# Cross attention: key transfers in thirds, kept token statistics, three buffers of exponentials, and sums ended by ScalarE and in other steps

### What does this kernel compute?

```python
def mha(q, k, v):                       # 16 heads of 8 channels
    scores = jnp.einsum('bqhd,bkhd->bhqk', qh, kh) / jnp.sqrt(jnp.asarray(d, q.dtype))
    attn = jax.nn.softmax(scores, axis=-1)
    out = jnp.einsum('bhqk,bkhd->bqhd', attn, vh)
    return out.reshape(B, Nq, C)
...
# cross0:
q = h @ q_w + q_b
kv = context @ kv_w + kv_b
k, v = jnp.split(kv, 2, axis=-1)
h = mha(q, k, v) @ cross_o_w + cross_o_b
...
# cross1:
q_c = _ln(x) @ W_qc + b_qc
kv_c = _ln(context) @ W_kvc + b_kvc       # LN_EPS = 1e-06
c_attn_w = jax.nn.softmax(jnp.einsum('bhqd,bhsd->bhqs', q_c, k_c) * scale, axis=-1)
c_attn_out = jnp.einsum('bhqs,bhsd->bhqd', c_attn_w, v_c)
...
# cross3, whose x_kv is the same context:
h = (x - mu) / jnp.sqrt(var + EPS)        # EPS = 1e-05
return (1.0 + scale)[:, None, :] * h + bias[:, None, :]
...
kv = (xkv @ Wkv + bkv).reshape(B, Lkv, 2, nh, dh)
scores = jnp.einsum('bqhd,bkhd->bhqk', q, k) / jnp.sqrt(jnp.float32(dh))
attn = jax.nn.softmax(scores, axis=-1)
out = jnp.einsum('bhqk,bkhd->bqhd', attn, v).reshape(B, Lq, H)
```

### Which lines change?

The key transfers are issued in thirds of the context (18 transfers for 6), the first two of them before this example's last scores are through, and GpSimd splits one third to its end before the next. The exponentials have three buffers, not four. cross1 keeps mean and variance of the context tokens in a tile for all examples, and cross3 (`measured`) takes them from there in place of computing them. The statistics of cross1 move to steps 6 to 13. The bank SUM is copied out by ScalarE at step 9; VectorE works on the copy (at steps 10 to 14 in cross0, 17 to 22 in the others), and ScalarE adds the bias with two instructions, at step 16 or 23. The turn of the maxima is at step 2 for cross1 and cross3.

```diff
@@ -91,0 +92 @@
+MV = keep("ctx_mean_var", [P, NB, CHUNKS, 2])
@@ -575 +575,0 @@
-NFIN = 6
@@ -577 +577 @@
-def finish_part(dve, link, o_read, bank, sel, den, b, bv, part):
+def finish_part(dve, link, raw, part):
@@ -580,4 +579,0 @@
-    half = bank[:, 0:NHALF * 2 * TOK].rearrange("p (u a q) -> p u a q", u=NHALF, a=2)
-    if part == 0:
-        link(dve.tensor_scalar(sel[:, :, :], half[:, :, 0, :], mask[:, 0:1], None, ALU.mult))
-        link(dve.scalar_tensor_tensor(sel[:, :, :], half[:, :, 1, :], mask[:, 1:2], sel[:, :, :], ALU.mult, ALU.add))
@@ -585 +581,5 @@
-        dve.sem_inc(o_read, 1)
+    both = raw[:, :].rearrange("p (u a q) -> p u a q", u=NHALF, a=2)
+    sel, den = both[:, :, 0, :], both[:, :, 1, :]
+    if part == 0:
+        link(dve.tensor_scalar(sel, sel, mask[:, 0:1], None, ALU.mult))
+        link(dve.scalar_tensor_tensor(sel, den, mask[:, 1:2], sel, ALU.mult, ALU.add))
@@ -587 +587 @@
-        link(dve.stream_shuffle(den[:, :, :], sel[:, :, :], DEN_ROWS))
+        link(dve.stream_shuffle(den, sel, DEN_ROWS))
@@ -589,3 +589 @@
-        link(dve.reciprocal(den[:, :, :], den[:, :, :]))
-    elif part == 3:
-        link(dve.tensor_tensor(sel[:, :, :], sel[:, :, :], den[:, :, :], ALU.mult))
+        link(dve.reciprocal(den, den))
@@ -593,3 +591 @@
-        c0 = COLS[bv][0]
-        link(dve.tensor_tensor(AT[:, :, bass.ds(b * TOK, TOK)], sel[:, :, :],
-                               C[:, c0:c0 + NHALF].rearrange("p (u o) -> p u o", o=1).to_broadcast([P, NHALF, TOK]), ALU.add))
+        link(dve.tensor_tensor(sel, sel, den, ALU.mult))
@@ -893 +889 @@
-def cross_attend(name, kv, bk, bv, nth, normed=False, eps=1e-6, modulated=False):
+def cross_attend(name, kv, bk, bv, nth, normed=False, eps=1e-6, modulated=False, measured=False):
@@ -915 +911 @@
-    NPACK = (MROWS + 2 * TERMS) * 16
+    NPACK = (MROWS + 4 * TERMS) * 16
@@ -919 +915 @@
-    PROBS = 4
+    PROBS = 3
@@ -923 +919 @@
-    TURN_AT = 1
+    TURN_AT = 2 if normed else 1
@@ -927,3 +923,7 @@
-    FINISH = {9: (0,), 10: (1,), 12: (2,), 14: (3, 4)}
-    STATS = {4: range(0, 2), 5: range(2, 4), 6: range(4, 6), 7: range(6, 8), 8: range(8, 12)}
-    AGGR = {10: range(0, 6), 11: range(6, 12)}
+    NFINISH = 5
+    FINISH = {17: (0,), 18: (1,), 21: (2,), 22: (3,)} if normed else {10: (0,), 11: (1,), 12: (2,), 14: (3,)}
+    SUMS_AT, BIAS_AT = LATE + 1, 23 if normed else 16
+    STATS = {} if measured else {6 + i: range(2 * i, 2 * i + 2) for i in range(CHUNKS // 2)}
+    AGGR = {} if measured else {12: range(0, 6), 13: range(6, 12)}
+    VAR_AT = 4 if measured else 13
@@ -973,2 +973 @@
-        sel = st.sb("own_head", [P, NHALF, TOK])
-        den = st.sb("denominators", [P, NHALF, TOK])
+        raw = st.sb("sums", [P, NHALF * 2 * TOK])
@@ -985,0 +985 @@
+        out_ready = st.sem("out_ready")
@@ -992 +991,0 @@
-            mv = st.sb("mean_var", [P, CHUNKS, 2])
@@ -1059 +1058,3 @@
-                        sp.wait_ge(score_ps, at(b * NU))
+                        for t in range(3):
+                            sp.wait_ge(score_ps, at(b * NU - 8 if t < 2 else b * NU))
@@ -1061 +1062,2 @@
-                            sp.wait_ge(kparts_ready, at(p * NKPART + (3, 9, 12)[K_PART[j]]))
+                                k = slice(t * TBLK, (t + 1) * TBLK)
+                                sp.wait_ge(kparts_ready, at(p * NKPART + 4 * t + (1, 3, 4)[K_PART[j]]))
@@ -1063 +1065 @@
-                            sp.dma_start(kx[rp][term_rows(j), :, :], kp[K_PART[j]][:, :]).then_inc(packed_in, 16)
+                                sp.dma_start(kx[rp][term_rows(j), :, k], kp[K_PART[j]][:, k]).then_inc(packed_in, 16)
@@ -1099 +1101 @@
-                    pool.tensor_tensor(mrstd[:, :], mv[:, :, 0], rstd[:, :], ALU.mult).then_inc(rstd_ready, 1)
+                    pool.tensor_tensor(mrstd[:, :], MV[:, t, :, 0], rstd[:, :], ALU.mult).then_inc(rstd_ready, 1)
@@ -1100,0 +1103,2 @@
+                    if measured:
+                        pool.wait_ge(ctx_in, loads_before + (t + 1) * NCTX)
@@ -1125 +1128,0 @@
-                        for k in ks:
@@ -1312,0 +1315,13 @@
+                    def sums_out():
+                        act.wait_ge(pv_done, at(b * NU))
+                        act.wait_ge(out_ready, at((b - 1) * NHALF))
+                        act.sem_inc(passed, 1)
+                        act.activation(raw[:, :], ps[:, SUM, 0:NHALF * 2 * TOK], ACT.Copy).then_inc(sums_read, 1)
+                    def biased():
+                        act.wait_ge(fin, at(b * NFINISH))
+                        act.sem_inc(passed, 1)
+                        for h in range(NHALF):
+                            act.activation(AT[:, h, bass.ds((b - 1) * TOK, TOK)], raw[:, 2 * h * TOK:(2 * h + 1) * TOK],
+                                           ACT.Identity, bias=col(bv, h)).then_inc(out_ready, 1)
@@ -1321,0 +1337,4 @@
+                        if prev and u == SUMS_AT:
+                            sums_out()
+                        if prev and u == BIAS_AT:
+                            biased()
@@ -1338 +1356,0 @@
-                            dve.wait_ge(xn_ready, at(t * 3))
@@ -1341,2 +1359,4 @@
-                        dve.bn_aggr(mv[:, c, :], stats[:, c, :]).then_inc(stats_done, 1)
-                    if u == max(AGGR):
+                        dve.bn_aggr(MV[:, t, c, :], stats[:, c, :]).then_inc(stats_done, 1)
+                    if u == VAR_AT:
+                        dve.wait_ge(xn_ready, at(t * 3))
+                        if not measured:
@@ -1344 +1364 @@
-                        dve.tensor_scalar(ve[:, :], mv[:, :, 1], eps, None, ALU.add).then_inc(var_ready, 1)
+                        dve.tensor_scalar(ve[:, :], MV[:, t, :, 1], eps, None, ALU.add).then_inc(var_ready, 1)
@@ -1374,4 +1394,4 @@
-                                dve.wait_ge(pv_done, at(b * NU))
-                                flink = Chain(dve, fin, b - 1, NFIN)
-                            finish_part(dve, flink, sums_read, ps[:, SUM, :], sel, den, b - 1, bv, part)
-                            assert part < 4 or flink.n == NFIN
+                                dve.wait_ge(sums_read, at(b))
+                                flink = Chain(dve, fin, b - 1, NFINISH)
+                            finish_part(dve, flink, raw, part)
+                            assert part < 3 or flink.n == NFINISH
@@ -1902 +1922 @@
-    lambda: cross_attend("cross3", "kv3", "bkc3", "bvc3", 2, normed=True, eps=1e-5, modulated=True),
+    lambda: cross_attend("cross3", "kv3", "bkc3", "bvc3", 2, normed=True, eps=1e-5, modulated=True, measured=True),
```

More of the change, by code:

```diff
@@ L1058, in period @@
                                     sp.wait_ge(ones_set, OPEN + p + 1)
-                                sp.wait_ge(score_ps, at(b * NU))
-                                for j in range(TERMS):
-                                    sp.wait_ge(kparts_ready, at(p * NKPART + (3, 9, 12)[K_PART[j]]))
-                                    sp.sem_inc(passed, 1)
-                                    sp.dma_start(kx[rp][term_rows(j), :, :], kp[K_PART[j]][:, :]).then_inc(packed_in, 16)
+                                for t in range(3):
+                                    sp.wait_ge(score_ps, at(b * NU - 8 if t < 2 else b * NU))
+                                    for j in range(TERMS):
+                                        k = slice(t * TBLK, (t + 1) * TBLK)
+                                        sp.wait_ge(kparts_ready, at(p * NKPART + 4 * t + (1, 3, 4)[K_PART[j]]))
+                                        sp.sem_inc(passed, 1)
+                                        sp.dma_start(kx[rp][term_rows(j), :, k], kp[K_PART[j]][:, k]).then_inc(packed_in, 16)
                             if soon and not normed:
@@ L1337, in statistics @@
                                 if c == 0:
-                                    dve.wait_ge(xn_ready, at(t * 3))
                                     dve.wait_ge(stats_done, at(t * 2 * CHUNKS + CHUNKS))
                                     dve.sem_inc(passed, 1)
-                                dve.bn_aggr(mv[:, c, :], stats[:, c, :]).then_inc(stats_done, 1)
-                            if u == max(AGGR):
-                                dve.wait_ge(stats_done, at((t + 1) * 2 * CHUNKS))
-                                dve.tensor_scalar(ve[:, :], mv[:, :, 1], eps, None, ALU.add).then_inc(var_ready, 1)
+                                dve.bn_aggr(MV[:, t, c, :], stats[:, c, :]).then_inc(stats_done, 1)
+                            if u == VAR_AT:
+                                dve.wait_ge(xn_ready, at(t * 3))
+                                if not measured:
+                                    dve.wait_ge(stats_done, at((t + 1) * 2 * CHUNKS))
+                                dve.tensor_scalar(ve[:, :], MV[:, t, :, 1], eps, None, ALU.add).then_inc(var_ready, 1)
                         def period(b, r, prev, now, nxt, prep, soon, load):
```

### What did one profiled run look like?

One profiled execution on the slowest core, in us unless ns is written; L12 is line 12 of the kernel. 1 busy time (PEld: TensorE's weight loads), 2 busy tenths in 40 slices (PEclk: granted clock), 3 DMA queues, 4 the chain that ended last, 5 costly groups with the idle time before them and its releaser, 6 DMA issues. The chain is left out here.

```text
span 5119.3 us, 164404 instructions
## 1 busy us (share of the span) xinstructions
PE 4290.9 (84%) x66734; PEld 2534.8 (50%) x66734; DVE 3840.5 (75%) x7190; ACT 3057.9 (60%) x6807; POOL 1919.2 (37%) x2298
## 2 busy tenths in 40 slices
PE   4769999999975758999999987687864999999997
PEld 3535555555533524555555543366542555555553
DVE  3878888888834867888988874443346898888885
ACT  1536777777742525777777773233432777777775
POOL 2233333333202236565655620000005565555650
PEclk7569999999986568999999998688976999999998
DMA  1224444444300214443444420255003344444431
GB/s 45 62 52 103 111 101 103 101 106 106 75 3 21 62 34 95 103 100 87 100 97 96 100 49 2 73 171 147 1 8 78 87 101 93 95 100 92 100 81 34
DMA packets 377236, 406.32 MB, mean 79 GB/s; under 512 B 111260, under 2 KB 293916, under 8 KB 376232
## 3 DMA queue, kind: packets, MB, share of 16 engines
q1 hardware_dynamic: 376488, 395.82, 33.8%
HBM read 131.28 MB, written 2.25 MB: 26 GB/s over the span
## 5 line engine op out<-in xcount | busy, mean ns | idle before, releaser
L1370 DVE TRANSPOSE_TENSOR_REDUCE cross_block_max<-cross_psum 128x25 f32<-128x800 f32 x2304 | 2267.2, 1004 | 395.6 <-PE cross_psum L1178 355.9
L1310 ACT ACTIVATE cross_prob<-cross_psum 128x400 f32<-128x400 f32 x4608 | 2065.4, 501 | 452.5 <-PE cross_psum L1222 280.3
L1234 PE MATMUL cross_psum<-cross_prob,cross_v_and_ones 128*32 128x200 f32 x18432 | 1276.8, 348 | 76.9 <-DVEq L585 68.2
L1178 PEld LDWEIGHTS cross_psum<-cross_q_packed,cross_k_packed 64*128 64x128 bf16 x18432 | 480.4, 95 | 918.9 <-DVE cross_block_max L1370 477.4
L1178 PE MATMUL cross_psum<-cross_q_packed,cross_k_packed 64*128 64x100 bf16 x18432 | 829.4, 209 | 125.0 <-DVE cross_block_max L1370 116.2
L1222 PE MATMUL cross_psum<-cross_q_packed,cross_k_packed 64*128 64x100 bf16 x18432 | 819.9, 206 | 56.2 <-ACT cross_prob L1310 33.5
L1124 POOL CAST cross_k_part<-cross_k_rest 128x512 bf16<-128x512 f32 x288 | 177.0, 615 | 1252.7 <-ACT cross_k_rest L1283 1252.2
L1222 PEld LDWEIGHTS cross_psum<-cross_q_packed,cross_k_packed 64*128 64x128 bf16 x18432 | 545.1, 94 | 172.7 <-ACT cross_prob L1310 78.4
L1234 PEld LDWEIGHTS cross_psum<-cross_prob,cross_v_and_ones 128*32 128x32 f32 x18432 | 367.4, 108 | 277.7 <-DVEq L585 77.6
L1201 PE MATMUL cross_psum<-cross_ctx_channels,weights 128*128 128x512 f32 x576 | 343.9, 682 | 35.0 <-DMA cross_ctx_channels<-in_ctx_t 18.7
L1126 POOL TENSOR_TENSOR cross_k_rest<-cross_k_rest,cross_k_part 128x512 f32<-128x512 f32 x288 | 333.9, 1159 | 51.9 <-POOL cross_k_part L1127 34.5
(11 more groups left out here) (210 smaller groups left out, 4922.4 us busy)
## 6 DMA issues: line engine op xcount, KB each, us to landing
cross_k_packed<-cross_k_part SPq DMA_DIRECT2D x576, 384.0 KB
cross_ctx_tokens<-in_ctx_n SPq DMA_DIRECT2D x64, 704.0 KB, 4.6
attend_ctx_channels<-in_ctx_t SPq DMA_DIRECT2D x32, 722.0 KB, 8.3
cross_ctx_channels<-in_ctx_t SPq DMA_DIRECT2D x32, 704.0 KB, 5.3
attend_ctx_tokens<-in_ctx_n SPq DMA_DIRECT2D x32, 665.5 KB
cross_q_packed<-cross_q_part SPq DMA_DIRECT2D x576, 25.0 KB
self_q_packed<-self_q_part SPq DMA_DIRECT2D x96, 100.0 KB
self_k_packed<-self_k_part SPq DMA_DIRECT2D x96, 100.0 KB
```

Source lines behind the costliest of these rows:

```text
L1178: mm = pe.matmul(flat[:, o:o + TOK], kx[rn][rows, pr, k0:k0 + P], qx[rn][rows, pr, :], start=True, stop=True, tile_position=(a * SLOT, 0))
L1234: mm = pe.matmul(ps[32 * j:32 * j + 32, SUM, half_ * 2 * TOK:(half_ + 1) * 2 * TOK], v[rv][:, c0:c0 + 32], prob[:, k % PROBS, :, j * TOK:( ...
L1310: act.activation(prob[:, k % PROBS, a, :], ps[:, bank_of("S", u, a, r), 0:GT], ACT.Exp, scale=ISQ).then_inc(prob_ready, 1)
L1370: dve.tensor_reduce(bmax[:, u, :], flat[:, base:base + 2 * GT].rearrange("p (k i) -> p k i", i=32), AX.X, ALU.max, apply_transpose=True).t ...
```

### How fast was the old version?

| what | number |
|---|---|
| median of 3 runs | 5116.03 us |
| profiled execution, its own time / its span | 5121.11 us / 5119.3 us |
| PE, DVE, ACT, POOL busy in the span | 84%, 75%, 60%, 37% |
| cross0, 800 to 1050 us: PE / DVE / ACT busy of 250 us | 243.54 / 219.40 / 191.26 us |
| cross1, 2300 to 2600 us: PE / DVE / ACT busy of 300 us | 276.90 / 267.19 / 222.89 us |
| cross3, 4300 to 4600 us: PE / DVE / ACT busy of 300 us | 276.92 / 265.12 / 225.83 us |
| share of the DMA engines in these three stretches | 0.47, 0.44, 0.44 |
| granted clock in these three stretches | 1.00 |

### What was expected?

TensorE was taken to set the pace in all three cross stages (92 to 97% busy), idling twice a period in cross3 for VectorE. 61 + 32 - 6 = 87 us gained gave 5029 us; forecast 5032, range 4965 to 5100 us.

### Did it help?

Change in run time: -2.2%.

| | before | after |
|---|---|---|
| median | 5119.64 us (5112.25 to 5124.56) | 5001.46 us (4994.69 to 5007.7) |
| span of the profiled execution | 5119.3 us | 4995.3 us |
| cross0, from the clearing of its chunk maxima to its last ones | 1072.7 us | 1048.8 us |
| cross1, the same | 1184.2 us | 1150.3 us |
| cross3, the same | 1195.6 us | 1132.5 us |

The ratio is 0.9775, with an interval of 0.9763 to 0.9788. Of the 124 us between the two spans, 24 lie in cross0, 34 in cross1 and 63 in cross3. These lengths start with the clearing of the chunk maxima, so they hold the 62 to 93 us in which a stage fills its pipeline; 7 of cross3's 63 us lie there. A period is read from one start of VectorE's chunk maxima (L1352 before, L1372 after) to the next.

The account below looks back on a forecast made before the run.

Parts of the forecast that it names:

- a sum of 87 us gained: Whole kernel: 61 us gained in cross3 plus 32 in cross1 less 6 lost in cross0, giving 5029 us, forecast as 5032.
- they move nothing: Key transfers, all cross stages: may start some 4 us sooner, not needed before the next period, so no gain.
- VectorE's sums, cross1 and cross3: TensorE's two waits for VectorE shrink: about 1.0 us a period in cross1 (32 us), 1.9 in cross3 (61 us).
- the 1.1 us for the bank of sums: cross3: TensorE idles 1.08 us a period until VectorE, late, has read the bank of sums; should nearly go.
- the 1.26 us in cross3: TensorE's idle time a period behind the reciprocal and bias addition of steps 12 and 14; should nearly go.
- the 1.09 us of the bias addition: All cross stages: the change takes this VectorE work away in every period.
- cross0: 6 us lost: TensorE 97% full and ScalarE gets work in plain steps without slack: 0.2 us a period lost, 6 us.
- The third buffer of exponentials: Three buffers cost nothing, since the products that free one stand ahead of the scores in TensorE's order.
- The way to the slower side: 18 issues fill 21 us of queue, packed queries come late: 224 us lost against 87, about 5250 us; slower 0.08.
- The 1.16 us: Transfer queue: time per issue that six took, used to price 18 issues at 21 us.

### Why was the prediction right, and where it was not?

The forecast was 5032 us, from a sum of 87 us gained, in a range of 4965 to 5100; measured were 5001.46 us, 118 under the kernel before. The direction and the range held, and the sum was 31 us too small. The main cause of the outcome was not in it, so that the number came out within the range is in part luck. With the parts put in one after the other, the stages took, in us:

| | cross0 | cross1 | cross3 |
|---|---|---|---|
| before | 1072.7 | 1184.2 | 1195.6 |
| with the key transfers in thirds | 1040.8 | 1179.3 | 1189.4 |
| and the sums ended by ScalarE in other steps | 1048.1 | 1169.2 | 1169.8 |
| and the kept and moved statistics and the third buffer | 1047.9 | 1159.9 | 1132.7 |
| and the turn of the maxima at step 2, the whole change | 1048.8 | 1150.3 | 1132.5 |

In this order the sums and the statistics, which the forecast counted at 87 us, gave 69; the thirds, which it put at nothing, gave 43, and the turn, which had no term, 9.

**The main cause is the key transfers in thirds.** The prediction said that they move nothing, since the keys are not needed before the next period. That step failed. With the thirds alone the kernel took 5076 us, 38 less; with all of the change but the thirds it took 5121 us, as slow as the kernel before. The keys were never late. But for some microseconds in each period the whole transfers, with the context or the packed queries behind them, filled the DMA engines, and TensorE stopped for 1 to 3 us where the program has no wait. Before, this hit 12 of cross0's periods, and a period with a stop of 2 us was 3.3 us longer than the one before it. The trace had it: cross0's periods of 31.6 to 34.9 us, and waits for "issue" of up to 2.0 us. The text ahead of the prediction calls the rhythm steady in cross0 from 800 to 1050 us; it is not, as the periods there last 31.7 to 33.2 us. The prediction read one period of cross3 and took it for all.

That the load is to blame was shown by leaving out half of the key bytes, with whole transfers and everything else of the change: all stops vanished, and the time was 5045 us for 5121. What TensorE waits for there is, by the traces, its own instructions. They come through a queue of their own, which has 534 packets of 16 KB in the profiled run of the kernel before, one to each 256 of TensorE's 136,909 instructions (below its packets, MB and share of the 16 engines):

```profile
q8 instruction: 534, 8.75, 0.8%
```

In the traces of the two kernels and the eight others the products of TensorE have 87 idle times of 0.85 us or more for "issue" in the steady periods of the three stages. In 86 of them such a packet ended 1.2 to 1.75 us before TensorE went on; at a moment taken at random one had done so in 8% of cases. For the 52 idle times over 1.2 us the packet had started 7.9 to 12.2 us after the one before it, where the median of a stage is 6.4 to 7.3 us. At the stop of 1.99 us in cross0 it ran from 1095.97 to 1097.37 us, TensorE went on at 1098.85, and the packet before it had started at 1084.16. What in the full DMA engines holds the packet back was not shown.

The Trainium skill, "Runtime: NRT & Kernel Launch", Instruction fetch mechanics, says that each sequencer fetches its next page of instructions through a DMA queue of its own while it runs the present one, at a cost mostly hidden; the traces agree on the queue and not on the cost here. The Trainium skill, "DMA: Bandwidth & Descriptors", Queues, rings and completion order, says that a DMA engine drains a whole packet of one ring before it turns to another. By that rule pieces of 1 KB in place of 3 KB would let others in sooner. The run with the thirds all started late agrees: TensorE's idle time for "issue" in 920 us of cross0 fell from 19.2 to 1.8 us. It does not prove the rule, as its transfers were also spread over 13.6 us of the queue in place of 6.6.

**The early start of two thirds** is a part of its own. With all thirds started after the last scores, the 18 transfers kept the packed queries waiting behind them, and TensorE waited for these 13.1 us in 17 periods of cross0. That kernel took 5096 us, 20 more than with the early start.

**The second part of the thirds is GpSimd's order.** From the run with half the key bytes to the changed kernel, 5043.4 to 4995.3 us in their spans, cross0 and cross3 still gain 13 and 31 us. GpSimd now splits a third of the keys while the next is still being made. It is done 8.6 us after ScalarE's last third of the keys, where the old order takes 11.1, so VectorE's mask operations fall less on GpSimd's long instructions: the multiplication takes 0.28 us in cross0 where the old order has 1.17, and in cross3 the second mask operation takes 0.43 us for 1.10. TensorE's 17.4 us of waits for VectorE's block maxima in 920 us of cross0 are gone. The prediction did not look at GpSimd. That the order does this is read from the two traces: they differ in the transfers too, and no run changed the order alone.

**VectorE's sums, cross1 and cross3: 32 and 61 us forecast, 34 and 63 measured.** The waits were the right ones: the 1.1 us for the bank of sums are gone, and of the 1.26 us in cross3 0.46 are left. But the sizes agree partly by luck. By the table above the sums and the statistics gave cross1 19 us of its 34, the thirds 5 and the turn 10; in cross3 they gave 57 of 63. And the gain is only there when the stops are gone: with the sums alone the median period fell to 34.9 us in both stages, 23 stops took half or more of that back (9 us were left in each stage), cross0 lost 5.5 us, and the kernel took 5116 us. The prediction also thought that VectorE loses the 1.09 us of the bias addition. In cross1 it lost nothing: the two mask operations, which read PSUM before (0.38 and 0.43 us), read SBUF now and take 0.94 and 1.08 us while GpSimd normalises, and VectorE's busy time is 32.2 us of a 34.3 us period where it was 31.6 of 35.5. The bias addition's own 1.09 us was such a number; the same instruction took 0.37 us in cross0. So what cross1 gained came from the place of the work and not from its amount. In cross3 the kept statistics are the largest part, 37 us, with the turn of the maxima worth nothing there. The forecast gave cross3 61 us and cross1 32 for sums and statistics together, without a share for each.

**cross0: 6 us lost was forecast, 24 us gained.** The term itself was of the right size: the sums cost cross0 5.5 us by themselves and 7 us on top of the thirds. The 32 us that the thirds give it were missing.

**The turn of the maxima at step 2** had no term. With the turn put back to step 1 in the changed kernel the time was 5021.51 us, 20 more; 10 us of this lie in cross1 and the rest in stages that have no part in it.

**The third buffer of exponentials** costs nothing, as said: with the thirds and the sums in place cross0 took 1047.9 us with three and 1048.1 with four.

**The way to the slower side,** a queue filled by 18 issues at 1.16 us, did not come in the changed kernel: they take 0.75 us each, 13.4 us in a period, and TensorE's products wait 0.8 us for the queries in the whole run. The way itself is real: with all thirds started late TensorE did wait for the queries, 13.1 us in cross0. What keeps it away is the early start, and the prediction had the transfers start sooner but gave that no worth. The 1.16 us was no price of an issue alone: of the 6.98 us 1.2 were a wait before the sixth transfer, and the issues took 0.58 to 1.36 us each.

### What carries over to other kernels?

Read the length of every period, not one of them: a spread of 10% in a pipeline without branches is time that somebody takes. Where TensorE stops in the middle of a group that has no wait, look at the share of the DMA engines in that stretch; a large transfer that nobody waits for can still be the costliest thing in the stage, and smaller pieces, spread and started sooner, were the cure here. The queue of the instructions in the trace shows whether TensorE waits for its own program. Small pieces alone were not enough: more transfers in one queue hold up what stands behind them, unless they start sooner. And where a part "gives nothing" by itself, look whether its gain stands in the median period and is lost in others, before it is thrown away.

### What did the runs show of the hardware that was not expected?

- A long transfer can stop TensorE without giving it any late data: 86 of 87 idle times of 0.85 us or more for "issue" ended 1.2 to 1.75 us after a 16 KB packet of TensorE's instruction queue, and with half the bytes of the large transfers they were gone.
- After a longer idle time of TensorE the granted clock falls more often. In the three stages of all the traces it fell after 1 of 408 idle times of 1.2 to 1.35 us, after 17 of 33 of 1.6 to 1.7 us and after all 11 of over 2.1 us. The idle time alone does not decide it: equal waits of 1.64 us in one kernel did both. After 1.64, 1.99 and 3.13 us the clock was 0.62 in the mean of 4.5 us, 0.56 to 0.59 over 4 us and 0.50 over 4 us.
- VectorE beside a busy GpSimd: a mask multiplication of 128x200 from SBUF took 0.28 us where no long instruction of GpSimd ran with it and 0.94 to 1.17 us beside one, a cast of 50x32 0.17 and 1.16 us (cross0 before and after). The same multiplication from PSUM took 0.38 us beside such an instruction. The Trainium skill, "SBUF — State Buffer", says that GpSimd and some VectorE operations lock a shared pair of ports for a whole instruction; the rows agree, as these operations end 0.03 to 0.2 us after GpSimd's instruction.
- Smaller pieces did not cost the DMA engines time. From 2300 to 2600 us, in cross1, the queue of the transfers (packets, MB, share of 16 engines) was, with all of the change but the thirds:

```profile
q1 hardware_dynamic: 28059, 28.05, 43.4%
```

and after:

```profile
q1 hardware_dynamic: 44851, 28.70, 36.9%
```
